# First mixture of a macaron network: rounding as an item of its own, two buffers for evicted transposes, logits' sums at a slot's head

## What was changed

The rounding of the gated values (hi and lo) leaves the item `up` and becomes an item `lo`, behind what else the slot holds. Transposes of later tokens and of expert rows are evicted into two buffers in turn, AUX and the last 512 columns of RT (which SC also uses). `lg` goes to the head of its slot. The position arithmetic becomes three items in slots 32, 33 and 34, and `oa`, `sl`, `tab` and the first two `xr` come one slot later. In the first pass five fills stand behind the first four transposes, where none stood.

```diff
--- before.py
+++ after.py
@@ -243,12 +243,13 @@
 
 
     COUNTS = {
-        "up": {"up": 2, "sil": 1, "mul": 1, "hi": 1, "lo": 1},
+        "up": {"up": 2, "sil": 1, "mul": 1}, "lo": {"hi": 1, "lo": 1},
         "down": {"dn": 1}, "yo": {"yo": 4, "yod": 2}, "sca": {"sca": 96}, "zput": {"zo": 16},
         "wt": {"wh": 1, "wo": 1},
         "norm": {"z": 1},
         "tp": {"ax": 1, "aa": 1, "fh": 1, "al": 1}, "lg": {"ax": 1, "ad": 1},
-        "best": {"best": 1}, "oh": {"oh": 1}, "tot": {"ax": 1, "ad": 1}, "pos": {"ax": 1, "ad": 1, "gd": 1, "ge": 1, "pm": 1},
+        "best": {"best": 1}, "oh": {"oh": 1}, "tot": {"ax": 1, "ad": 1}, "pos": {"ax": 1, "ad": 1, "gd": 1, "ge": 1},
+        "slot": {"pm": 1},
         "oa": {"oa": 1}, "sl": {"sl": 1}, "tab": {"ad": 1, "tab": 1},
         "xt": {"ax": 1, "aa": 1, "fh": 1, "al": 1},
         "consts": {"k0": 1, "wr": 1, "gb": 48}, "wrr": {"wr": 1},
@@ -285,6 +286,7 @@
         self.GI, self.FROM, self.TO = (cut(RV, 420 + COLS * k, COLS) for k in range(3))
         self.ONE, self.TB = cut(RT, 0, 4, COLS), cut(RT, 168, 4, COLS)
         self.TOK, self.AWY = cut(RT, 336, COLS), cut(RT, 378, COLS)
+        self.AUXS = self.AUX[:, :], cut(RT, 1992, 512)
         self.VH = c.place("VH", [128, 64], F32R, at=rt_at + 4 * 968)
         self.OA = c.place("OA", [128, 2, 4, SLOTS], F32R, at=z_at)
         self.OB = c.place("OB", [128, 2, 4, 4, COLS], F32R, at=z_at + 4096)
@@ -305,8 +307,9 @@
             self.same_half.update(zip(mine[1:], mine))
         uses = [it for it in self.items if it[0] in ("tp", "lg", "tot", "pos", "tab", "xt")]
         self.bank_before = dict(zip(uses[1:], uses))
-        users = [it for it in self.items if it[0] in ("tp", "xt")]
-        self.aux_before = dict(zip(users[1:], users))
+        users = [it for it in self.items if it[0] == "xt" or it[0] == "tp" and it[2] >= 2]
+        self.aux_before = dict(zip(users[2:], users))
+        self.aux_of = {it: self.AUXS[k % 2] for k, it in enumerate(users)}
         for it in self.items:
             counts = dict(self.COUNTS.get(it[0], {}))
             if it[0] == "ld":
@@ -333,7 +336,7 @@
         self.ahead = [[("ld", n, 0), ("ld", n, 1), ("stats", n, 0, 4)], [("stats", n, 4, 8)]]
         seq = [("consts", n), *self.ahead[0], *self.ahead[1], ("root", n, 0, 8)]
         seq += [("norm", n, i, i + 4) for i in (0, 4)] + [("wrr", n), ("wt", n, 0), ("fill", n, 8 if self.first else 2)]
-        seq += [("tp", n, h, c) for h in range(2) for c in range(2)] + [("fill", n, 0 if self.first else 3)]
+        seq += [("tp", n, h, c) for h in range(2) for c in range(2)] + [("fill", n, 5 if self.first else 3)]
         slots = [[] for _ in range(72)]
         slots[0].append(("lg", n, 0))
         slots[2].append(("lg", n, 1))
@@ -352,20 +355,22 @@
             slots[s0].append(("tp", n, h, 0))
             slots[s0 + 1].append(("tp", n, h, 1))
             lg_at = s0 + 5 if h < 7 else s0 + 3
-            slots[lg_at].append(("lg", n, h))
+            slots[lg_at].insert(0, ("lg", n, h))
             if h % 2:
                 slots[lg_at + 1].append(("best", n, h // 2))
         slots[30].append(("oh", n))
         slots[31].append(("tot", n))
         slots[32].append(("pos", n))
+        slots[33].append(("keep", n))
+        slots[34].append(("slot", n))
         for h in range(2):
             slots[1 + h].append(("zput", n, h))
         for k in range(PIECES):
-            at = 35 + 5 * k // 3
+            at = 36 + 5 * k // 3
             slots[at].append(("oa", n, k))
             slots[at + 2].append(("sl", n, k))
-        slots[64].append(("tab", n))
-        slots[65] += [("xr", n, 0), ("xr", n, 1)]
+        slots[65].append(("tab", n))
+        slots[66] += [("xr", n, 0), ("xr", n, 1)]
         slots[50].append(("xput", n, 7))
         last = len(self.units) - 1
         for ui, (e_, u, hs) in enumerate(self.units):
@@ -379,8 +384,7 @@
                 elif e_ is not None and e_ + 1 < E0 and 3 <= j < 7:
                     sl[1] = [("xt", n, e_ + 1, j - 3)]
                 for h in hs:
-                    seq.append(("up", n, s, h))
-                    seq += sl[h]
+                    seq += [("up", n, s, h), *sl[h], ("lo", n, s, h)]
                 if s:
                     seq.append(("down", n, s - 1))
                     if j == 0:
@@ -412,7 +416,7 @@
 
     def halves(self, s):
 
-        return [("up", self.call, s, h) for h in self.units[s // 8][2]]
+        return [("lo", self.call, s, h) for h in self.units[s // 8][2]]
 
     def pe(self, e, w, it):
         c, p, n = self.c, self.c.p, self.call
@@ -521,14 +525,17 @@
         if k == "up":
             s, h = it[2:]
             NH = 512 if self.part(it)[0] is None else 366
-            hs = slice(NH * h, NH * h + NH)
             w.wait_ge(*p.at("up", it, 1))
             if it in self.same_half:
                 w.wait_ge(*p.at("mul", self.same_half[it]))
             else:
                 w.wait_ge(*p.at("al", ("tp", n, 0, h)))
             e.activation(self.SIL[:, h, 0:NH], c.bank(2 * self.up_at[it] % 3, NH), ACT.Silu).then_inc(*p.one("sil"))
-            w.wait_ge(*p.at("mul", it))
+        elif k == "lo":
+            s, h = it[2:]
+            NH = 512 if self.part(it)[0] is None else 366
+            hs = slice(NH * h, NH * h + NH)
+            w.wait_ge(*p.at("mul", ("up", *it[1:])))
             if s >= 2:
                 w.wait_ge(*p.at("dn", ("down", n, s - 2)))
             e.activation(self.FHH[:, s % 2, 0, hs], self.PROD[:, h, 0:NH], ACT.Copy).then_inc(*p.one("hi"))
@@ -545,9 +552,11 @@
             if early:
                 src, full = c.bank(4 + 2 * h + cc), (self.PROD if h else self.SIL)[:, cc, :]
             else:
-                src, full = c.bank(3, nh), self.AUX[:, 0:nh]
+                src, full = c.bank(3, nh), self.aux_of[it][:, 0:nh]
                 if it in self.aux_before:
                     w.wait_ge(*p.at("al", self.aux_before[it]))
+                if it == ("xt", n, 0, 0):
+                    w.wait_ge(*p.at("pm", ("slot", n)))
             w.wait_ge(*p.at("ax", it))
             w.wait_ge(*p.at("gb", ("consts", n)))
             e.activation(full, src, ACT.Identity, bias=c.GB[:, 1, cc:cc + 1],
@@ -597,12 +606,15 @@
         elif k == "up":
             s, h = it[2:]
             NH = 512 if self.part(it)[0] is None else 366
-            hs = slice(NH * h, NH * h + NH)
             w.wait_ge(*p.at("up", it))
             w.wait_ge(*p.at("sil", it))
-            w.wait_ge(*(p.at("lo", self.same_half[it]) if it in self.same_half else p.at("al", ("tp", n, 1, h))))
+            w.wait_ge(*(p.at("lo", ("lo", *self.same_half[it][1:])) if it in self.same_half else p.at("al", ("tp", n, 1, h))))
             e.tensor_tensor(self.PROD[:, h, 0:NH], self.SIL[:, h, 0:NH], c.bank((2 * self.up_at[it] + 1) % 3, NH),
                             ALU.mult).then_inc(*p.one("mul"))
+        elif k == "lo":
+            s, h = it[2:]
+            NH = 512 if self.part(it)[0] is None else 366
+            hs = slice(NH * h, NH * h + NH)
             w.wait_ge(*p.at("hi", it))
             e.tensor_tensor(self.FHH[:, s % 2, 1, hs], self.PROD[:, h, 0:NH],
                             self.FHH[:, s % 2, 0, hs].bitcast(F32), ALU.subtract).then_inc(*p.one("lo"))
@@ -629,11 +641,11 @@
             w.wait_ge(*p.at("fh", it))
             if k == "tp":
                 early = h < 2
-                full = (self.PROD if h else self.SIL)[:, cc, :] if early else self.AUX[:, :]
+                full = (self.PROD if h else self.SIL)[:, cc, :] if early else self.aux_of[it]
                 hs = slice(512 * (h % 2), 512 * (h % 2) + 512)
                 hi, lo = self.FH[h // 2][:, 0, cc, hs], self.FH[h // 2][:, 1, cc, hs]
             else:
-                full, hs = self.AUX[:, 0:366], slice(366 * h, 366 * h + 366)
+                full, hs = self.aux_of[it][:, 0:366], slice(366 * h, 366 * h + 366)
                 hi, lo = self.XT[it[2] % 2][:, 0, cc, hs], self.XT[it[2] % 2][:, 1, cc, hs]
             e.tensor_tensor(lo, full, hi.bitcast(F32), ALU.subtract).then_inc(*p.one("al"))
         elif k == "lg":
@@ -667,6 +679,10 @@
             e.tensor_copy(self.TOT, c.bank(3).rearrange("p (a b) -> p a b", b=8)).then_inc(*p.one("ad"))
         elif k == "pos":
             self.positions(e, w, it)
+        elif k == "keep":
+            self.kept(e, w)
+        elif k == "slot":
+            self.slot_of(e, w)
         elif k == "xs":
             _, u, hs = self.units[it[2]]
             w.wait_ge(*p.at("dn", ("down", n, 8 * it[2] + 7)))
@@ -694,7 +710,6 @@
 
 
         c, p = self.c, self.c.p
-        flat = lambda v: v.rearrange("p s i -> p (s i)")
         w.wait_ge(*p.mine())
         e.tensor_tensor(c.GT[:, 1, :], self.M8[:, :, 1], self.M8[:, :, 0], ALU.subtract).then_inc(*p.one("gd"))
         for x in range(8):
@@ -706,9 +721,14 @@
         w.wait_ge(*p.mine())
```

(12 more changed lines are left out.)

## What the kernel has to compute

```python
h = _layernorm(x, ln_g, ln_b).reshape(Tn, D)          # 4096 x 256
logits = h @ Wr                                       # 7 routed experts
top_vals, top_idx = jax.lax.top_k(logits, TOP_K)      # 2 of 7
gates = jax.nn.softmax(top_vals, axis=-1)
...
pos = jnp.sum(jnp.cumsum(onehot, axis=0) * onehot, axis=-1) - 1
keep = pos < CAPACITY                                 # 732 places in each expert
...
a = jnp.einsum('ecd,edf->ecf', xe, W1)
b = jnp.einsum('ecd,edf->ecf', xe, W3)
ye = jnp.einsum('ecf,efd->ecd', jax.nn.silu(a) * b, W2)
...
shared = jax.nn.silu(h @ W1s) * (h @ W3s) @ W2s       # FF = 1024, all 4096 tokens
out = routed + shared
# x = x + 0.5 * out
```

## Baseline

| | |
|---|---|
| time, median of 3 runs | 2972.54 us (2971.9 to 2976.63) |
| the profiled execution | 2977.58 us, its span 2975.8 us |
| TensorE busy | 2806.7 us, 94% |
| VectorE busy | 1855.6 us, 62% |
| ScalarE busy | 1633.4 us, 55% |
| mean granted clock of TensorE | 0.977 |

### Profiler output for the unedited kernel

One profiled execution on the slowest core, in us unless ns is written; L12 is line 12 of the kernel. 1 busy time (PEld: TensorE's weight loads), 2 busy tenths in 40 slices (PEclk: granted clock), 3 DMA queues, 4 the chain that ended last, 5 costly groups with the idle time before them and its releaser, 6 DMA issues.

```text
span 2975.8 us, 55341 instructions
## 1 busy us (share of the span) xinstructions
PE 2806.7 (94%) x22765; PEld 2198.6 (74%) x22765; DVE 1855.6 (62%) x3753; ACT 1633.4 (55%) x2460; POOL 539.4 (18%) x478
## 2 busy tenths in 40 slices
PE   8999999997999999999999977998899999998998
PEld 7788999996767768889999955996333434333898
DVE  7675555547877676755555477876534464436776
ACT  4334455543543444345555433775688878892676
POOL 0001132312000000011423144553000000001343
PEclk9999999998999999999999989999999999998999
DMA  4223343323000012122433244774442252523675
GB/s 145 68 64 95 93 99 77 87 75 92 3 3 23 3 61 75 64 89 85 103 85 89 75 146 126 199 199 110 106 128 51 52 126 58 123 42 115 181 202 143
DMA packets 237852, 279.70 MB, mean 94 GB/s; under 512 B 23811, under 2 KB 219040, under 8 KB 237600
## 3 DMA queue, kind: packets, MB, share of 16 engines
q1 hardware_dynamic: 205296, 228.75, 26.5%
q0 software_dynamic: 30720, 45.85, 8.0%
q10 hardware_dynamic: 1584, 1.57, 0.2%
HBM read 204.58 MB, written 72.88 MB: 93 GB/s over the span
## 4 chain that ended last, share of the span: by engine, by line
PE 69%; DVE 18%; ACT 5%; issue 4%; DMA 2%; POOL 1%; DVEq 0%; POOLq 0%; ACTq 0%
PE PS L162 16%; PE PS L163 15%; PE PS L164 15%; PE PS L2914 12%; PE PS L1003 6%; PE PS L170 2%; DVE SM L194 1%; DVE FW L612 1%; DVE PROD L604 1%; ACT FW L540 1%; DVE FHH L607 1%; ACT FHH L534 1%; ACT Z L573 1%; DVE SM L1378 1%; PE PS L496 1%
## 5 line engine op out<-in xcount | busy, mean ns | idle before, releaser
L3064 ACT ACTIVATE P<-PS 128x1024 f32<-128x1024 f32 x512 | 484.8, 1047 | 99.7 <-PE PS L2914 98.0
L162 PE MATMUL PS<-FH,FW 128*128 128x366 f32 (+1 forms) x1408 | 509.6, 362 | 12.3 <-ACT SIL L530 6.0
L163 PE MATMUL PS<-FH,FW 128*128 128x366 f32 (+1 forms) x1408 | 501.7, 356 | 0.0
L164 PE MATMUL PS<-FH,FW 128*128 128x366 f32 (+1 forms) x1408 | 499.4, 355 | 0.0
L534 ACT ACTIVATE FHH<-PROD 128x366 fp32r<-128x366 f32 (+1 forms) x352 | 195.4, 555 | 531.1 <-DVE PROD L604 531.1
L607 DVE TENSOR_TENSOR FHH<-PROD,FHH 128x366 fp32r<-128x366 f32 (+1 forms) x352 | 209.9, 596 | 218.7 <-ACT FHH L534 218.7
L162 PE MATMUL PS<-FW,FHH 128*122 128x256 f32 (+1 forms) x1184 | 341.2, 288 | 1.5 <-DVE FHH L607 1.5
L163 PE MATMUL PS<-FW,FHH 128*122 128x256 f32 (+1 forms) x1184 | 335.5, 283 | 0.0
L164 PE MATMUL PS<-FW,FHH 128*122 128x256 f32 (+1 forms) x1184 | 335.3, 283 | 0.0
L604 DVE TENSOR_TENSOR PROD<-SIL,PS 128x366 f32<-128x366 f32 (+1 forms) x352 | 206.8, 587 | 153.4 <-PE PS L164 151.9
L162 PEld LDWEIGHTS PS<-FH,FW 128*128 128x128 f32 x1408 | 267.0, 190 | 36.6 <-ACT SIL L530 10.6
(11 more groups left out here) (458 smaller groups left out, 5589.5 us busy)
## 6 DMA issues: line engine op xcount, KB each, us to landing
WS<-L_ffn_w_dram SPq DMA_DIRECT2D x256, 256.0 KB, 3.8
WST<-L_ffn_W_dram SPq DMA_DIRECT2D x168, 256.0 KB, 3.5
S<-parts_scratch SPq DMA_DIRECT2D x60, 384.0 KB, 8.1
parts_scratch<-PT SPq DMA_DIRECT2D x28, 512.0 KB, 4.0
WST<-L_ffn_W1s_dram SPq DMA_DIRECT2D x40, 256.0 KB, 3.0
WST<-L_ffn_W3s_dram SPq DMA_DIRECT2D x40, 256.0 KB, 3.5
WST<-L_ffn_W2s_dram SPq DMA_DIRECT2D x40, 256.0 KB, 4.0
xa_scratch<-X SPq DMA_DIRECT2D x17, 512.0 KB, 5.2
```

The costliest lines, as they stand in the source:

```text
L162: e.matmul(o, lh, rh, start=start, stop=False, skip_group_check=True)
L163: e.matmul(o, ll, rh, start=False, stop=False, skip_group_check=True)
L164: return e.matmul(o, lh, rl, start=False, stop=stop, skip_group_check=True)
L3064: e.activation(self.PR[K % 3][:, 2 * jj:2 * jj + 2, :].rearrange("p a b -> p (a b)"), c.pair(2 * ((2 * K + jj) % 3)), ACT.Exp, scale=0.25) ...
```

## A guess before measuring

The prediction took TensorE to bound both passes of the first mixture, except in their routing stretches. Its terms, 14 - 2 + 0.5 = 12.5 us off, gave 2960 us, range 2950 to 2971 us.

## On the chip

New time over old: 0.9896, so faster.

| | before | changed |
|---|---|---|
| time, median of 5 runs | 2972.56 us (2971.9 to 2979.56) | 2941.39 us (2939.69 to 2944.6) |
| span of the profiled execution | 2975.8 us | 2938.0 us |
| VectorE busy in the span | 1855.6 us | 1843.3 us |
| TensorE's mean granted clock | 0.977 | 0.982 |

The ratio to before is 0.9896, with a 95% interval of 0.9884 to 0.9909: 31.2 us less, about 1.0%.

The account below looks back on a forecast made before the run.

Parts of the forecast that it names:

- The cause: Routing stretches of the first mixture's two passes: what moves is the wait in the middle of an item; the work stays.
- about two thirds of these items: Of the 44 shared half steps, about two thirds have slot work that can now fill VectorE's wait for ScalarE's rounding.
- VectorE's stand: In 44 shared half steps VectorE stood 30.7 us waiting for ScalarE's rounding, 0.70 us each.
- ScalarE's wait for the product: ScalarE no longer stands for VectorE's product before evicting a transpose, which had kept TensorE waiting 2.8 us at once.
- only half of the gaps counted: Both passes' routing stretches: half of TensorE's 27.5 us counted as gain, 14 us, as not all gaps close.
- VectorE was called nearly full: In the routing stretches VectorE is nearly full, so not all of TensorE's gaps close.
- 27.5 us: TensorE's idle time and lost clock at 20 to 100, 150 to 200 and 1100 to 1200 us, together 27.5 us.
- the stretches counted: Losses were taken from 20 to 100 and 150 to 200 us, first pass, and 1100 to 1200 us, second pass.
- The deductions: About 2 us taken off the gain for rounded values that come later and one-hot work starting a slot later.
- The 0.5 us: Splitting the position arithmetic was put at a gain of 0.5 us.
- The fills, put at nothing: First pass: five added fills cover a 2.4 us wait and keep the clock up until about 24 us; net nothing.
- 4.0 was the estimate: Five added fills in the first pass, at 0.79 us each, were to cost 4.0 us.

## Afterwards

### Why the prediction was right in its cause and wrong in its size

The prediction took 12.5 us off and said 2960 us; 31.2 us came off, 2941.39 beside 2972.56.

**The cause held.** The gain comes from moving the rounding of the gated values (hi on ScalarE, the remainder lo on VectorE) behind the slot's other work: most of it by that alone, and next to none without it. With that alone the kernel took 2950.03 us beside 2974.68 for the kernel before (24.6 us less); with everything else of the change and the rounding left ahead it took 2971.86 (2.8 us less, ratio 0.999, interval 0.9981 to 1.0). Before, each half step was product, rounding, remainder across three handovers, and VectorE stood 0.70 us for ScalarE's rounding in each of 44, 30.7 us in the first 250. Now other work of the slot fills that time, and 9.1 us are left in 48; the prediction had said that about two thirds of these items had work to fill it.

ScalarE too went through its list in order: a transpose ready in bank 3 was evicted only after ScalarE had stood 3.66 us for VectorE's product. The Trainium skill ("TensorE: Matmul & The Clock Gate", "Architectural detail: the array is 16× 32×32, not 1× 128×128") says that the queues of ScalarE and VectorE are strictly first in, first out. The trace agrees, by those 3.66 us.

**Two waits, not one.** The prediction named VectorE's stand and ScalarE's wait for the product, and both are real. With VectorE's remainder behind the slot's other work and ScalarE's rounding ahead of it, the kernel took 2957.79 us, a gain of 17; the other way round 2970.62, a gain of 4; with both behind, a gain of 31. Which bank use TensorE waited for, in the first 320 us, points to how: with the remainder left ahead it waited 4.3 us for VectorE's sum of the logits to leave bank 3, as VectorE stood 34.2 us for the rounding; with the rounding left ahead it waited 2.2 us for ScalarE's evictions from that bank and 1.6 us for the sum.

**The step that failed: only half of the gaps counted, as VectorE was called nearly full.** The prediction added up 27.5 us of idle time and slow clock of TensorE and took half of it. It read VectorE's busy share of 71 to 77% in the first pass's stretches (28.39 us of 40, 30.20 of 40, 38.65 of 50) as a limit that would keep the other half. But of the 21.4 us between 20 and 100 us in which VectorE was not busy, 9.8 were the very stand that the change removes. The changed kernel shows how full VectorE may be without holding TensorE. Window of its second pass: length, busy us (instructions) of TensorE, weight loads, VectorE, ScalarE, GpSimd, granted clock, DMA share, GB/s.

```profile
1080.00:1100.00 20.00, 20.00 (x127) 17.67 (x125) 19.06 (x70) 11.73 (x17) 0.00 (x0) 1.00 0.28 93
```

VectorE is busy for 95% of these 20 us, and TensorE has no idle time.

The halving was most wrong in the clock. Between 20 and 250 us the kernel before lost 11.0 us idle and, at clocks of 0.88, 0.93 and 0.97 up to 150 us, 9.1 us of full speed. With the rounding moved alone 4.9 us of idle time were left, so somewhat more than half had closed, but the clock was 1.00 throughout. (About 2 us of the 9.1 are the slow stretch up to 24 us, whose place the kernel does not settle by itself, see the last section. In the second pass the clock came back in part, to 0.98 from 0.95.) Two windows of the kernel with the rounding moved alone:

```profile
60.00:100.00 40.00, 37.59 (x254) 33.68 (x252) 31.44 (x111) 19.75 (x29) 0.00 (x0) 1.00 0.29 93
100.00:150.00 50.00, 47.77 (x276) 40.78 (x277) 33.86 (x115) 19.53 (x28) 0.00 (x0) 1.00 0.16 53
```

With the whole change 1.5 us idle were left there and the clock stayed at 1.00: 9.5 us of idle time and 9.1 us of clock, 18.6 of the 19.4 us by which the first pass ended earlier.

**The second step: the stretches counted.** The 27.5 us left out 100 to 150 us (2.0 us idle, and 1.5 us for a clock of 0.97), 200 to 250 us (0.6 us idle) and 1200 to 1300 us (2.1 us idle). With these it is 33.7 us. Measured, from the ends of the passes, were 19.4 and 14.1 us, 33.4 together. That the two sums meet is partly luck: the changed kernel keeps 3.1 us of idle time in these stretches (0.6 between 60 and 100 us, 0.95 between 100 and 150, 1.6 in the second pass), and about as much was won that these windows do not account for. But as an estimate the whole sum was good, and half of a part of it was not.

**The deductions.** The prediction took off 2 us for rounded values that come later and for one-hot items a slot later. They did not appear: in the changed kernel no wait of TensorE in the first 320 us names the remainder or the one-hot rows, while before 0.8 us was waited for the latter. The 0.5 us that it gave to the position arithmetic in three items was not tried by itself.

**The fills, put at nothing, are worth nothing that can be told.** Without them the changed kernel took 2938.49 us (ratio 0.9887, interval 0.9871 to 0.9904) against 2941.39 (0.9896, 0.9884 to 0.9909). Five of them took 3.9 us, and 4.0 was the estimate, but by luck: it took 0.79 us, the mean length of one row, for a fill, while a fill is two rows that start 0.39 us apart. Compared with the trace of before they seemed to gain 1.3 us by the second logits (27.16 instead of 28.49 us), but the trace without them has those at 25.66 us. Whether they keep the clock up, as the prediction said, is open; see the last section.

**The other parts.** Without the second eviction buffer the changed kernel took 2944.57 us (ratio 0.9898, interval 0.9882 to 0.9915), which cannot be told from 2941.39. Between the rounding moved alone, 2950.03 us, and the changed kernel without fills, 2938.49, lie 11.5 us, or 9.6 by the two passes alone. They belong to the logits' sum at the slot's head, the later position and one-hot items and the second buffer. A trace shows the first at work: with the sum last in its slot, transposes waited 2.4 us at once for bank 3, with it first 0.5 us in all. How the rest divides was not tried. These parts are worth that only with the rounding moved, since without it all of the rest together gained 2.8 us.

### What to carry to other kernels

Where several engines walk one list in order, an item that goes from one engine to the other and back makes each stand for the other in the middle; cut the item at that handover and put other work of the list in between, on both engines, since doing it on one alone gave 17 or 4 of 31 us here. An engine's busy share is no ceiling for such a change as long as part of its idle time is that very stand: take it off before you call the engine full. When the gaps of the bounding engine are short and come with stretches of slow clock, sum idle time and lost clock over all windows of the stage and let the range reach up to the whole; do not halve the two alike, since here, in the first pass, the clock came back whole when little more than half of the idle time had closed.

### What the runs showed of the hardware that was not expected

TensorE's slow clock, 0.5 of full speed and so the lower of its two levels, 1.2 GHz, did not come at the same place for the same work. In the kernel before it lasted from about 18 to 24 us, behind an idle time of 2.4 us. The changed kernel without fills issues the same products to TensorE up to there, and its stretch came earlier, during the transposes. Windows of that kernel:

```profile
14.00:16.00 2.00, 2.00 (x11) 2.00 (x11) 1.86 (x6) 1.51 (x3) 0.00 (x0) 0.50 1.10 349
16.00:18.00 2.00, 0.98 (x5) 0.58 (x3) 2.00 (x3) 1.94 (x4) 0.00 (x0) 0.73 1.10 348
18.00:20.00 2.00, 1.74 (x8) 1.47 (x9) 0.89 (x3) 1.95 (x4) 0.00 (x0) 1.00 1.10 355
```

The same holds with fills: the changed kernel had a clock of 1.00 over its first 20 us, and the one with only ScalarE's rounding put back, with the same list on TensorE, 0.91. So a cold stretch at the start is not settled by the kernel alone, and one trace each way is no proof of what fills there do.

Nor does the length of one gap settle it. In the kernel before, a gap of 2.4 us that ended at 18.24 us was followed by a clock of 0.50 up to 24 us. With the rounding moved alone TensorE also stood 2.4 us at once, before 69.85 us, and the granted clock from 60 to 100 us was 1.00. What makes the difference no run here shows.
